# Written-out edge passes, and the far values of both columns formed on ScalarE

**Profiler page.** The page is one execution under the profiler, slowest core; times in us unless marked ns, Lnnn a source line. Parts: engine busy times, 40 slices in busy tenths (PEclk is TensorE's granted clock), DMA queues, the critical chain, the costliest instruction groups (busy, mean ns, idle before and its releaser), DMA issues. The chain is left out here.

```text
span 7162.3 us, 105608 instructions
## 1 busy us (share of the span) xinstructions
PE 5072.6 (71%) x22029; PEld 3885.9 (54%) x22029; DVE 3919.2 (55%) x14764; ACT 2626.4 (37%) x7924; POOL 3496.5 (49%) x3634
## 2 busy tenths in 40 slices
PE   0112997499788618984888688629599887777698
PEld 0001776366566417763666566517266555666576
DVE  6611666433466641115888688761377644888622
ACT  0001555322344402213777577501411152444321
POOL 3676776577277427604776477400077601444100
PEclk9955777799778659996999799759799995555599
DMA  4113333000133325542444233300144500000000
GB/s 187 33 42 48 103 100 78 15 10 10 55 104 104 69 84 178 177 148 83 104 103 87 83 102 102 60 22 2 30 130 130 118 6 6 6 6 6 17 12 18
DMA packets 399966, 497.86 MB, mean 70 GB/s; under 512 B 213760, under 2 KB 308155, under 8 KB 398620
## 3 DMA queue, kind: packets, MB, share of 16 engines
q0 software_dynamic: 150976, 312.71, 18.3%
q1 hardware_dynamic: 240156, 168.36, 8.1%
q10 hardware_dynamic: 8640, 14.97, 0.6%
HBM read 423.65 MB, written 72.12 MB: 69 GB/s over the span
## 5 line engine op out<-in xcount | busy, mean ns | idle before, releaser
L852 PE MATMUL e_psO<-e_ROWS,e_S 128*128 128x257 f32 (+3 forms) x4080 | 1336.9, 458 | 67.9 <-DVE e_ROWS L936 62.2
L755 POOL DMA_INDIRECT e_ROWS<-table,src_other x840 | 826.0, 983 | 418.9 <-issue 221.9
L755 POOL DMA_INDIRECT e_ROWS<-table,dst_other x880 | 842.3, 957 | 296.0 <-issue 241.5
L852 PEld LDWEIGHTS e_psO<-e_ROWS,e_S 128*128 128x128 f32 x4080 | 870.1, 247 | 155.7 <-issue 60.5
L2283 POOL DMA_INDIRECT e_ROWS<-table,src_other x420 | 401.7, 956 | 619.6 <-POOLq L80 491.9
L765 ACT ACTIVATE e_ST<-e_psS 128x256 f32<-128x256 f32 x1020 | 389.7, 382 | 768.7 <-PE e_psS L883 764.7
L883 PE MATMUL e_psS<-ident,e_S 128*128 128x128 f32 x2040 | 509.0, 340 | 167.0 <-DVE e_S L1028 159.9
L807 ACT ACTIVATE e_VAL<-e_S,e_FAR 128x128 f32<-128x128 f32 x1520 | 508.0, 391 | 219.2 <-DVE e_FAR L1013 218.7
L867 PEld LDWEIGHTS e_psZ<-e_NB,e_ST 128*128 128x128 f32 x2400 | 405.4, 240 | 292.2 <-issue 291.7
L1549 PE MATMUL m_psA<-XT,m_W 128*128 x1440 | 408.6, 441 | 195.7 <-DMA m_W<-in_fw 132.8
L867 PE MATMUL e_psZ<-e_NB,e_ST 128*128 (+2 forms) x2400 | 443.3, 291 | 142.9 <-DVE e_NB L1000 125.4
(11 more groups left out here) (463 smaller groups left out, 10052.2 us busy)
## 6 DMA issues: line engine op xcount, KB each, us to landing
m_W<-in_mW SPq DMA_DIRECT2D x64, 1024.0 KB, 5.7
e_ROWS<-table,src_other POOLq DMA_INDIRECT x1260
e_ROWS<-table,dst_other POOLq DMA_INDIRECT x880
src_table<-os_fill ACTq DMA_DIRECT2D x20, 693.0 KB
e_FE<-src_table SPq DMA_DIRECT2D x210, 64.0 KB, 2.1
src_rec<-in_attr SPq DMA_DIRECT2D x3, 3234.0 KB
rows<-pt_zeros SPq DMA_DIRECT2D x4, 2048.0 KB, 13.0
m_XR<-rows SPq DMA_DIRECT2D x32, 256.0 KB
```

What stands on the lines that cost most here:

```text
L755: pool.indirect_dma_start(out=ROWS[:, v, i, :], out_offset=None, in_=table, in_offset=bass.IndirectOffsetOnAxis(ap=other[:, c:c + 1], axis ...
L852: ins = pe.matmul(psO[:, v % 2, i % each, 0:tw], S[:, v, i, :], ROWS[:, v, i, :], start=(shared or i == 0), stop=(shared or i == G - 1))
```

**Timings so far.**

| what | value |
|---|---|
| time, median of 3 runs | 7178.65 us (7175.38 to 7180.57) |
| time of the profiled execution, and its span | 7164.1 us, 7162.3 us |
| busy over the span: TensorE, VectorE, ScalarE, GpSimd | 71%, 55%, 37%, 49% |
| 6000 to 6400 us, in pass e7: busy TensorE, VectorE, ScalarE, GpSimd | 310.21, 320.00, 186.68, 175.48 of 400 us |
| the same stretch: granted TensorE clock | 0.50 |
| mean of ScalarE's two small operations per group in e7 (8 and 4 elements) | 216 ns, 192 ns |
| instructions | 105608 |

**Computes.**

```python
e = jax.nn.leaky_relu(a_src[src] + a_dst[dst], negative_slope=0.2)
e_max = jax.ops.segment_max(e, dst, num_segments=M)
ee = jnp.exp(e - e_max[dst])
denom = jax.ops.segment_sum(ee, dst, num_segments=M)
alpha = ee / (denom[dst] + 1e-16)
msg = h[src] * alpha[:, :, None]
agg = jax.ops.segment_sum(msg, dst, num_segments=M).reshape(M, HEADS * NUM_EXPERTS) + b_gat
```

**Modification.** The hardware loops of TensorE, ScalarE and VectorE in `edge_pass` and `edge_filter` are written out; VectorE loads the tile numbers group by group. In e7 ScalarE forms the far values of both columns, and VectorE takes one maximum over 512 elements. `send_tokens` and `take_results` are written out too: they give GpSimd the rows and slot numbers in place, without VectorE's copies, and `take_results` has a ring of 10 buffers in place of 5, each freed by itself.

```diff
             def values(it, j):
...
-                for i in range(G - 1 if joined else G):
+                for i in range(G):
                     for h in range(na):
                         ins = act.activation(VAL[:, v, i, h, :], S[:, v, i, :], ACT.Copy, scale=FAR[:, v, i, h:h + 1])
                 ins.then_inc(q["val"], 1)
...
-            with act.Fori(0, n_loop - 1) as it:
+            for it in range(n_loop):
                 for j in range(U):
                     body(it, j)
-            for j in range(U):
-                body(n_loop - 1, j)
...
             def join(it, j):
                 g, v = it * U + j, j % U
                 dve.wait_ge(q["val"], 1 + g + 1)
-                for h in range(na):
-                    ins = dve.scalar_tensor_tensor(out=VAL[:, v, 1, h, :], in0=S[:, v, 1, :],
-                                                   scalar=FAR[:, v, 1, h:h + 1], in1=VAL[:, v, 0, h, :],
-                                                   op0=ALU.mult, op1=ALU.max)
-                ins.then_inc(q["joined"], 1)
+                dve.tensor_tensor(VAL[:, v, 1, :, :], VAL[:, v, 1, :, :], VAL[:, v, 0, :, :], ALU.max)\
+                   .then_inc(q["joined"], 1)
...
-            with dve.Fori(0, n_loop - 1) as it:
-                tiles = unit_tiles(it * U)
+            for it in range(n_loop):
                 for j in range(U):
-                    body(it, j, tiles[j])
-            tiles = unit_tiles((n_loop - 1) * U)
-            for j in range(U):
-                body(n_loop - 1, j, tiles[j])
+                    tiles = tile_ids(nc, mybir.EngineType.DVE, tile_of, (it * U + j) * each, each)
+                    body(it, j, tiles if shared else tiles[0])
...
 def send_tokens(nc, tag, XR, slot, weight, rows):
...
-            copy(0)
-            with dve.Fori(1, NTG) as it:
-                copy(it)
...
-            with pool.Fori(0, NTG) as it:
-                for u in range(TG):
-                    pool.wait_ge(copied, 1 + it * (2 * TG) + 2 * u + 2)
+            pool.wait_ge(order, 1 + 4)
+            for t in range(NT):
+                u = t % TG
+                if t >= TG:
+                    pool.wait_ge(sent[u], 32 * (t // TG))
                     pool.nop(nofuse=True)
...
 def take_results(nc, k, tag, results, slot, weight):
...
-        Y = st.sb("Y", [P, TG, 2, D])
+        Y = st.sb("Y", [P, U, 2, D])
...
-            with pool.Fori(0, NTG) as it:
-                for u in range(TG):
-                    pool.wait_ge(noted, 1 + it * TG + u + 1)
-                    pool.wait_ge(kept, 1 + it * TG)
+            for t in range(NT):
+                u = t % U
+                if t >= U:
+                    pool.wait_ge(kept, 1 + t - U + 1)
                     pool.nop(nofuse=True)
```

More of the change, by code:

```diff
@@ L894, in _ @@
                 body(0, j)
-            with pe.Fori(0, n_loop - 1) as it:
+            for it in range(n_loop):
                 for j in range(U):
                     body(it, j)
-            for j in range(U):
-                body(n_loop - 1, j)
         @block.vector
@@ L1721, in send_tokens @@
     with stage(nc, tag) as st:
-        out = st.sb("out", [P, TG, D])
         no_slot = st.sb("no_slot", [P, 2, NT])
@@ L1725, in send_tokens @@
         to = st.sb("to", [P, 2, NT], I32)
-        idx = st.sb("idx", [P, TG, 2], I32)
         spare_i = st.sb("spare_i", [P, 1], I32)
         spare = st.sb("spare", [P, 1])
-        order, copied, spare_made = st.sem("order"), st.sem("copied"), st.sem("spare_made")
+        order, spare_made = st.sem("order"), st.sem("spare_made")
         sent = [st.gather_sem(f"sent{u}") for u in range(TG)]
@@ L1742, in _ @@
             dve.wait_ge(order, 1 + 4)
-            def copy(it):
-                for u in range(TG):
[L1746 to L1751, removed]
-            copy(0)
-            with dve.Fori(1, NTG) as it:
-                copy(it)
         @block.gpsimd
@@ L1760, in _ @@
                 .then_inc(spare_made, 1)
-            with pool.Fori(0, NTG) as it:
-                for u in range(TG):
-                    pool.wait_ge(copied, 1 + it * (2 * TG) + 2 * u + 2)
+            pool.wait_ge(order, 1 + 4)
[3 more added lines that the diff above has]
+                    pool.wait_ge(sent[u], 32 * (t // TG))
                     pool.nop(nofuse=True)
[L1765 to L1768, removed]
+                for i in range(2):
+                    pool.indirect_dma_start(
+                        out=rows, out_offset=bass.IndirectOffsetOnAxis(ap=to[:, i, t:t + 1], axis=0),
+                        in_=XR[:, t, :], in_offset=None).then_inc(sent[u], 16)
             for u in range(TG):
@@ L1993, in take_results @@
     with stage(nc, tag) as st:
-        idx = st.sb("idx", [P, TG, 2], I32)
-        Y = st.sb("Y", [P, TG, 2, D])
-        noted, first, kept = st.sem("noted"), st.sem("first"), st.sem("kept")
-        fetched = [[st.gather_sem(f"fetched{u}_{i}") for i in range(2)] for u in range(TG)]
+        Y = st.sb("Y", [P, U, 2, D])
+        first, kept = st.sem("first"), st.sem("kept")
+        fetched = [[st.gather_sem(f"fetched{u}_{i}") for i in range(2)] for u in range(U)]
         block = st.block()
@@ L2001, in _ @@
         def _(pool):
-            with pool.Fori(0, NTG) as it:
-                for u in range(TG):
-                    pool.wait_ge(noted, 1 + it * TG + u + 1)
-                    pool.wait_ge(kept, 1 + it * TG)
+            for t in range(NT):
+                u = t % U
+                if t >= U:
+                    pool.wait_ge(kept, 1 + t - U + 1)
                     pool.nop(nofuse=True)
[L2007 to L2010, removed]
+                for i in range(2):
+                    pool.indirect_dma_start(out=Y[:, u, i, :], out_offset=None, in_=results,
+                                            in_offset=bass.IndirectOffsetOnAxis(ap=slot[:, i, t:t + 1], axis=0))\
+                        .then_inc(fetched[u][i], 16)
@@ L2012, in _ @@
         @block.vector
         def _(dve):
[L2014 to L2034, removed]
+            for t in range(NT):
+                u = t % U
+                x = k.X[:, t, :]
+                for i, sem in ((0, first), (1, kept)):
+                    dve.wait_ge(fetched[u][i], (t // U + 1) * 16)
+                    if i == 1:
+                        dve.wait_ge(first, 1 + t + 1)
+                    dve.scalar_tensor_tensor(out=x, in0=Y[:, u, i, :], scalar=weight[:, i, t:t + 1], in1=x,
+                                             op0=ALU.mult, op1=ALU.add).then_inc(sem, 1)
@@ L2380, in _ @@
                 body(0, j, None)
-            with dve.Fori(0, n_loop - 1) as it:
-                tiles = tile_ids(nc, mybir.EngineType.DVE, tile_of, it * (U * G), U * G)
+            for it in range(n_loop):
                 for j in range(U):
[L2384 to L2387, removed]
+                    body(it, j, tile_ids(nc, mybir.EngineType.DVE, tile_of, (it * U + j) * G, G))
             for v in range(U):
```

**Forecast.** VectorE was taken to pace the router's pass and GpSimd's gathers the other passes of this kind. Gains of 100 us (router's pass), 30 us (other passes) and 20 us (tokens) sum to 150 us, so 7030 us, between 6960 and 7100.

**After the run.** Change in run time: -2.7%.

The changed kernel takes 6983.79 us, median of four runs (6980.29 to 6994.17), against 7179.61 us of the kernel before in the same rounds: a ratio of 0.9729, 95% interval 0.9712 to 0.9745, or 196 us less.

The account below looks back on a forecast made before the run.

Parts of the forecast that it names:

- The step that counted only half of the new join's 77 us: Router's pass: one maximum frees 0.48 us a group, 77 us over 160 groups; half counted, as ScalarE becomes as busy as VectorE.
- ScalarE was reckoned at 3.35 us a group: Router's pass: eight values 2.55 us, a copy 0.385 us and two small operations of about 0.2 us.
- VectorE's maximum: Router's pass: one maximum over 512 elements should cost about as much as the reduction over 512, 0.68 us.
- The loop's head: Router's pass: VectorE's gap per loop iteration, 70.9 us over 15 heads; writing the loop out gives back some 60 us.
- The 10 us kept back for single register loads: Router's pass: 10 us left for tile numbers, still loaded one per group, when the loop is written out.
- The other passes: Passes paced by GpSimd's gathers: only idle time beyond its own issue can shrink; 30 us, an estimate.
- Sending and taking tokens: Token stages: they lose copies and a wait per batch of five; 20 us, an estimate.
- The other side: Router's and third layer's passes: register loads stall VectorE or code arrives late; 380 us lost, 7410 us; slower 0.05.
- Late code: Router's and third layer's passes: longer code arrives late, the alternative to register-load stalls in the 380 us loss.

**Why the time fell by more than was forecast.**

The forecast was 7030 us, between 6960 and 7100; the kernel took 6983.79 us. Direction, place and range held, but the gain was 196 us where 150 was forecast, because two terms were too small.

**Main cause: VectorE paced the router's edge pass, and the change took two things off it.** The pass went from 662.7 to 512.3 us, 150 of the 183.5 us between the profiled spans. With only the four joins per group put back, the pass took 580.8 us and the kernel 7035.68 us; with only the new join, in the old loops, the pass took 546.8 us and the kernel 7059.08 us. Each part works alone, and they overlap: 82 and 116 us alone, 150 us together.

**The step that counted only half of the new join's 77 us, because ScalarE would become as busy as VectorE, failed.** With the loops written out, the new join is worth 68.5 us, not 40. ScalarE was reckoned at 3.35 us a group; in the changed kernel it was busy for 481 of the pass's 513 us, 3.0 us a group, because its small operations overlap the eight values and each other. VectorE, with the shorter join and one register load, takes 3.13 us, so it kept the pace and ScalarE held back nothing of the gain. ScalarE does come close: with one register load for ten groups, the groups without a load took 2.99 us, and there VectorE waited for ScalarE's weights. The profile puts VectorE's 0.20 us a group in the changed kernel down to these weights too, but with the old joins put back, where the weights were ready 1.7 us earlier, the same 0.20 us stand there; they are the register load's. With a matmul per group taken from TensorE the pass still took 512.1 us, and TensorE and ScalarE then waited for VectorE in each of the 127 groups of the stretch looked at, so TensorE, busy 504 of 513 us at a granted clock of 0.50 (its lower level, 1.2 GHz), is not the limit. VectorE's maximum was priced right: 0.68 us forecast, 684 ns measured. The Trainium skill, "VectorE: DVE Perf Modes", section "The TRN2 errata", gives a formula for the float32 addition of two tensors, by which 512 elements take 691 ns; the maximum of this trace agrees within 7 ns.

**The loop's head was priced right in kind and too low in size: 60 us forecast, 82 us measured** with the loops written out and the old joins. The idle time at the heads, 70.9 us over 15 of them, was all on the path. The 10 us kept back for single register loads were too little: a load holds VectorE's stream for about 0.3 us with the old joins, where a group took 3.59 us with a load and 3.29 without, and that is some 48 us over 160 groups, an estimate. What outweighed it was not in the sum: written-out code also runs faster between the heads, 3.29 us a group without a load where the loop took 3.62. The step to the next instruction after VectorE's running-base operation fell from 0.22 to 0.13 us, for instance; I put this down to the register instructions that a loop needs for its addresses, which no run shows by themselves. With the new join one load per group and one load of ten per ten groups gave the same pass, 512.3 and 513.2 us; the loads are not free there either, for a group without one took 2.99 us and not 3.13, which over 160 groups would be some 22 us, an estimate.

**The other passes: 30 us forecast, about 26 us found, but not by the mechanism named.** The argument was that GpSimd's gathers pace them and only waits beyond its own issue can shrink. The second layer's pass gave 1 us, the third layer's two passes 4 us together and the filter pass 1.5 us. Some 20 us came from the first pass alone, where TensorE's granted clock went from 0.70 to 0.81. The clock was 0.83 with the loops written out and the joins put back, 0.68 with the new join in the old loops, and 0.87 in the old loops with single register loads. So the rise does not need written-out code; it stood in those kernels in which VectorE no longer loads ten registers at the head of a loop. How that raises the clock, and whether the clock or the shorter heads made the pass shorter, no run separates, so that this term came out near its forecast is luck. Sending and taking tokens, with the expert stage between, gave 13 us of the 20 forecast, and that recurs: the three kernels with the old code there took 893 to 895 us from the second layer's pass to the third's, the five with the new code 881 to 883.

**The other side did not come.** Single register loads were feared at a microsecond each; with the old joins put back they showed as 0.2 us of idle time per group. In the two passes of the third layer, where half a microsecond a group was feared, the changed kernel lost nothing; inside the old hardware loops single loads made these two passes 45 us longer, about 0.1 us a group. Late code should show on VectorE as idle time that is put down to issue; from 6100 to 6500 us of the changed kernel the longest such time was 0.2 us.

**What to carry to other kernels.**

When one engine has no idle time but a gap at each loop head, both the gap and every microsecond of its body can be on the path, and writing the loop out may also save time between the heads. Before halving a gain because a second engine fills up, follow one group through both timelines: sums of durations count overlap twice, and an engine that is busy 98% of the time may still not be the limit. When the profile names an engine at a wait, look at the same place in a run where that engine was done long before; if the wait is the same there, something else makes it. Two changes that take load off the same engine need not add up, so time each alone before promising the sum. And equal times can hide a cost: one load of ten registers cost as much as ten single loads, and neither was free.

**What the runs showed of the hardware.**

- A load of one register from SBUF into VectorE's stream cost about 0.3 us a group where VectorE alone was the pace (3.59 us with it, 3.29 without, in written-out code; 3.96 and 3.62 in a loop). It shows as 0.2 us of idle time in written-out code and 0.28 us inside a loop. A load of ten registers showed 1.6 us on average and 2.2 at most in written-out code.
- The idle time at a loop's head depended on more than the load and the jump. The same head took 4.9 us on average with four joins per group in the body and 2.1 us with one; with a single load beside the jump it took 0.73 us. The Trainium skill, "Advanced Engine Details and Errata", section "Control Flow Timing", puts a compare-and-branch at about 108 ns; the 0.45 us by which that last head exceeds the other groups holds a jump and the loop's register work, so no run here shows the branch by itself.
- Eight ScalarE operations of 128 elements, one behind the other, take 2.45 us, though each is recorded at 388 ns: a row's mean overstates the pace of such a chain by about a quarter.
